# Whole-tile sums on VectorE for eighteen tiles, another order of the gelu's waits and new orders of all engines in a patch transformer block

### What is the reference?

```python
# x: (64, 12, 224, 224) f32; patches of 16 x 16, 196 tokens of width 192
pooled = x.reshape(B, 12, 14, 16, 14, 16).sum(axis=(3, 5))
h = einsum('bcij,ce->bije', pooled, channel_weights).reshape(B, 196, 192)
z = layernorm(h); q, k, v = split(z @ W_qkv + b_qkv)
h = h + softmax(q @ k.T / sqrt(192)) @ v
z = layernorm(h)
hid = gelu_tanh(z @ (w_fc * C0).T + b_fc * c0b)        # 768 wide
out = h + hid @ (w_proj * C1).T + b_proj * c1b
# C0, c0b, C1, c1b: masks that mix three widths and three ratios by alpha_e, alpha_r
```

### What was edited?

Tiles 0 to 17 are summed by one VectorE instruction of 1568 elements per partition in place of two of 784; tiles 18 to 23 stay halved. In `gelu` the wait for the hidden sum stays first for the first unit of a feed and comes last for the others, and the other two waits change places. All five engines have new orders, of which the diff shows the parts that are spoken of here: wqkv is loaded ahead of tile 0, and the load of tile 23 stands behind the stores of feed 0.

```diff
-HALVED = frozenset(range(0, 24))
+HALVED = frozenset(range(18, 24))
 SP_ORDER = (
-    ("load", 0), ("load_biases",), ("load_full",), ("load_wqkv",), ("load", 1), ("load", 2), ...
+    ("load_wqkv",), ("load_biases",), ("load_full",), ("load", 0), ("load", 1), ("load", 2), ...
...
-    ("load", 19), ("load", 20), ("load", 21), ("load", 22), ("load", 23), ("send", 0, 0), ("send", 0, 1),
+    ("load", 19), ("load", 20), ("load", 21), ("load", 22), ("send", 0, 0), ("send", 0, 1), ("load", 23),
 DVE_ORDER = (
...
-    ("reduce", 17, 1), ("reduce", 18, 0), ("norm1", 4), ("norm1", 5), ("reduce", 18, 1), ("reduce", 19, 0),
+    ("reduce", 17, 0), ("reduce", 18, 0), ("reduce", 18, 1), ("norm1", 4), ("norm1", 5), ("reduce", 19, 0),
...
-    ("maxima", 4), ("reduce", 22, 0), ("norm1", 6), ("maxima", 5), ("reduce", 22, 1), ("reduce", 23, 0),
+    ("maxima", 4), ("maxima", 5), ("norm1", 6), ("reduce", 22, 0), ("reduce", 22, 1), ("reduce", 23, 0),
...
             def gelu(f, t):
                 unit = HT * f + t
-                act.wait_ge(hidden_summed, unit + 1)
+                if t == 0:
+                    act.wait_ge(hidden_summed, unit + 1)
                 if unit >= H_BUFS:
+                    act.wait_ge(projected, 2 * (unit - H_BUFS + 1))
                     if unit - H_BUFS not in PLAIN_UNITS:
                         act.wait_ge(*split_done(unit - H_BUFS))
-                    act.wait_ge(projected, 2 * (unit - H_BUFS + 1))
+                if t > 0:
+                    act.wait_ge(hidden_summed, unit + 1)
```

More of the change, by code:

```diff
@@ L127 @@
 SP_ORDER = (
-    ("load", 0), ("load_biases",), ("load_full",), ("load_wqkv",), ("load", 1), ("load", 2), ("load", 3), ("load", 4),
+    ("load_wqkv",), ("load_biases",), ("load_full",), ("load", 0), ("load", 1), ("load", 2), ("load", 3), ("load", 4),
     ("load", 5), ("load", 6), ("load", 7), ("load_wfc",), ("load", 8), ("load", 9), ("load", 10), ("load", 11),
     ("load_wproj",), ("load", 12), ("load", 13), ("load", 14), ("load", 15), ("load", 16), ("load", 17), ("load", 18),
-    ("load", 19), ("load", 20), ("load", 21), ("load", 22), ("load", 23), ("send", 0, 0), ("send", 0, 1),
+    ("load", 19), ("load", 20), ("load", 21), ("load", 22), ("send", 0, 0), ("send", 0, 1), ("load", 23),
     ("send", 1, 0), ("send", 1, 1), ("send", 2, 0), ("send", 2, 1), ("send", 3, 0), ("send", 3, 1), ("send", 4, 0),
@@ L146 @@
-    ("reduce", 19, 1), ("join_out", 0), ("reduce", 20, 0), ("reduce", 20, 1), ("reduce", 21, 0), ("reduce", 21, 1),
-    ("maxima", 4), ("reduce", 22, 0), ("norm1", 6), ("maxima", 5), ("reduce", 22, 1), ("reduce", 23, 0),
-    ("reduce", 23, 1), ("context", 4), ("high_part", 1, 4), ("low_part", 1, 4), ("high_part", 1, 5), ("norm1", 7),
-    ("maxima", 6), ("scale_p", 7), ("context", 5), ("norm2", 4), ("maxima", 7), ("low_part", 1, 5), ("norm2", 5),
-    ("context", 6), ("join_out", 1), ("context", 7), ("norm2", 6), ("high_part", 2, 0), ("low_part", 2, 0),
@@ L151 @@
[L151 to L155, removed]
@@ L156 @@
-    ("low_part", 3, 5), ("low_part", 4, 0), ("high_part", 4, 1), ("low_part", 4, 1), ("high_part", 4, 2),
-    ("low_part", 4, 2), ("high_part", 4, 3), ("low_part", 4, 3), ("high_part", 4, 4), ("low_part", 4, 4),
-    ("high_part", 4, 5), ("low_part", 4, 5), ("join_out", 3), ("join_out", 4),
+    ("centre",), ("reduce", 0, 0), ("reduce", 1, 0), ("reduce", 2, 0), ("reduce", 3, 0), ("reduce", 4, 0),
+    ("reduce", 5, 0), ("norm1", 0), ("centre_basis",), ("norm1", 1), ("reduce", 6, 0), ("stack_g2",),
@@ new lines @@
+    ("reduce", 7, 0), ("maxima", 0), ("maxima", 1), ("reduce", 8, 0), ("reduce", 9, 0), ("context", 0),
+    ("reduce", 10, 0), ("norm1", 2), ("context", 1), ("reduce", 11, 0), ("stack_f",), ("norm1", 3), ("maxima", 2),
+    ("norm2", 0), ("norm2", 1), ("reduce", 12, 0), ("maxima", 3), ("reduce", 13, 0), ("reduce", 14, 0),
+    ("context", 2), ("context", 3), ("reduce", 15, 0), ("norm2", 2), ("norm2", 3), ("reduce", 16, 0),
+    ("reduce", 17, 0), ("reduce", 18, 0), ("reduce", 18, 1), ("norm1", 4), ("norm1", 5), ("reduce", 19, 0),
@@ new lines @@
+    ("reduce", 19, 1), ("join_out", 0), ("reduce", 20, 0), ("reduce", 20, 1), ("reduce", 21, 0), ("reduce", 21, 1),
+    ("maxima", 4), ("maxima", 5), ("norm1", 6), ("reduce", 22, 0), ("reduce", 22, 1), ("reduce", 23, 0),
+    ("reduce", 23, 1), ("high_part", 1, 4), ("context", 4), ("low_part", 1, 4), ("norm1", 7), ("maxima", 6),
+    ("scale_p", 7), ("context", 5), ("norm2", 4), ("high_part", 1, 5), ("low_part", 1, 5), ("maxima", 7),
+    ("norm2", 5), ("context", 6), ("join_out", 1), ("norm2", 6), ("context", 7), ("high_part", 2, 0),
@@ new lines @@
+    ("high_part", 2, 1), ("low_part", 2, 0), ("low_part", 2, 1), ("high_part", 2, 2), ("low_part", 2, 2),
+    ("high_part", 2, 3), ("low_part", 2, 3), ("high_part", 2, 4), ("norm2", 7), ("low_part", 2, 4),
+    ("high_part", 2, 5), ("low_part", 2, 5), ("scale_u", 7), ("high_part", 3, 0), ("high_part", 3, 1),
+    ("low_part", 3, 0), ("low_part", 3, 1), ("high_part", 3, 2), ("high_part", 3, 3), ("low_part", 3, 2),
+    ("low_part", 3, 3), ("high_part", 3, 4), ("join_out", 2), ("low_part", 3, 4), ("high_part", 3, 5),
@@ L159 @@
+    ("low_part", 3, 5), ("high_part", 4, 0), ("low_part", 4, 0), ("high_part", 4, 1), ("low_part", 4, 1),
+    ("high_part", 4, 2), ("low_part", 4, 2), ("high_part", 4, 3), ("low_part", 4, 3), ("high_part", 4, 4),
+    ("low_part", 4, 4), ("high_part", 4, 5), ("low_part", 4, 5), ("join_out", 3), ("join_out", 4),
 )
 PE_ORDER = (
-    ("warm", 4), ("idle", 3, 3), ("turn_cw",), ("idle", 3, 8), ("coefficients0",), ("queries_keys",), ("idle", 3, 8),
-    ("token_matrix",), ("idle", 3, 3), ("lane_matrix",), ("idle", 3, 6), ("coefficients1", 0), ("idle", 3, 6),
@@ L163 @@
[L163 to L197, removed]
@@ L198 @@
-    ("hidden", 3, 5), ("hidden", 4, 0), ("project_hi", 3, 3), ("project_lo", 3, 3), ("project_hi", 3, 4),
-    ("project_lo", 3, 4), ("add_resid", 4), ("hidden", 4, 1), ("hidden", 4, 2), ("project_hi", 4, 0),
-    ("project_hi", 3, 5), ("project_lo", 3, 5), ("hidden", 4, 3), ("project_lo", 4, 0), ("project_hi", 4, 1),
-    ("project_lo", 4, 1), ("hidden", 4, 4), ("hidden", 4, 5), ("project_hi", 4, 2), ("project_lo", 4, 2),
+    ("warm", 4), ("turn_cw",), ("coefficients0",), ("idle", 3, 8), ("queries_keys",), ("idle", 3, 8),
@@ new lines @@
+    ("token_matrix",), ("idle", 3, 3), ("lane_matrix",), ("idle", 3, 9), ("sum_rows", 0, 0), ("coefficients1", 0),
+    ("idle", 3, 6), ("sum_rows", 0, 1), ("idle", 3, 3), ("coefficients1", 1), ("idle", 3, 8), ("coefficients1", 2),
+    ("bases",), ("idle", 3, 1), ("sum_rows", 1, 0), ("sum_rows", 1, 1), ("idle", 3, 3), ("turn_basis",),
+    ("idle", 7, 1), ("idle", 3, 1), ("idle", 7, 1), ("gram_basis",), ("turn_phat", 0), ("idle", 3, 2), ("idle", 7, 4),
+    ("turn_phat", 1), ("idle", 3, 1), ("scores", 0), ("scores", 1), ("idle", 3, 1), ("idle", 7, 1), ("idle", 3, 3),
@@ new lines @@
+    ("idle", 7, 1), ("turn_probs", 0), ("idle", 7, 2), ("turn_probs", 1), ("weigh", 0), ("fold_f",), ("idle", 3, 1),
+    ("sum_rows", 2, 0), ("sum_rows", 2, 1), ("turn_u", 0), ("weigh", 1), ("idle", 3, 4), ("idle", 7, 3),
+    ("turn_u", 1), ("idle", 7, 1), ("idle", 3, 1), ("apply_g2", 0), ("turn_phat", 2), ("sum_rows", 3, 0),
+    ("sum_rows", 3, 1), ("idle", 7, 4), ("scores", 2), ("add_resid", 0), ("idle_into", 0, 2), ("apply_g2", 1),
+    ("idle_into", 0, 3), ("turn_phat", 3), ("turn_probs", 2), ("idle_into", 0, 2), ("scores", 3), ("idle_into", 0, 4),
@@ new lines @@
+    ("weigh", 2), ("turn_probs", 3), ("turn_uhat", 0), ("idle_into", 0, 1), ("turn_uhat", 1), ("idle_into", 0, 2),
+    ("weigh", 3), ("hidden", 0, 0), ("idle_into", 0, 1), ("hidden", 0, 1), ("idle_into", 0, 2), ("sum_rows", 4, 0),
+    ("hidden", 0, 2), ("turn_u", 2), ("turn_u", 3), ("project_hi", 0, 0), ("project_lo", 0, 0), ("apply_g2", 2),
+    ("apply_g2", 3), ("project_hi", 0, 2), ("hidden", 0, 3), ("idle_into", 0, 2), ("project_hi", 0, 1),
+    ("project_lo", 0, 1), ("hidden", 0, 4), ("hidden", 0, 5), ("project_lo", 0, 2), ("project_hi", 0, 3),
@@ new lines @@
+    ("turn_uhat", 2), ("sum_rows", 4, 1), ("turn_uhat", 3), ("sum_rows", 5, 0), ("sum_rows", 5, 1),
+    ("project_lo", 0, 3), ("idle_into", 0, 1), ("project_hi", 0, 5), ("project_hi", 0, 4), ("project_lo", 0, 4),
+    ("project_lo", 0, 5), ("hidden", 1, 0), ("hidden", 1, 1), ("add_resid", 1), ("idle_into", 1, 1), ("hidden", 1, 2),
+    ("turn_phat", 4), ("project_hi", 1, 1), ("turn_phat", 5), ("hidden", 1, 3), ("hidden", 1, 4), ("idle_into", 1, 1),
+    ("scores", 4), ("scores", 5), ("project_hi", 1, 2), ("sum_rows", 6, 0), ("sum_rows", 6, 1), ("project_hi", 1, 0),
@@ new lines @@
+    ("turn_probs", 4), ("project_lo", 1, 0), ("project_lo", 1, 1), ("project_lo", 1, 2), ("idle_into", 1, 1),
+    ("hidden", 1, 5), ("weigh", 4), ("turn_phat", 6), ("sum_rows", 7, 0), ("sum_rows", 7, 1), ("project_hi", 1, 3),
```

(55 more changed lines are left out.)

### What does the profiler show before the change?

The page is one execution under the profiler, slowest core; times in us unless marked ns, Lnnn a source line. Parts: engine busy times, 40 slices in busy tenths (PEclk is TensorE's granted clock), DMA queues, the critical chain, the costliest instruction groups (busy, mean ns, idle before and its releaser), DMA issues.

```text
span 107.0 us, 2149 instructions; the slowest of 8 cores (105.5 to 107.0 us)
## 1 busy us (share of the span) xinstructions
PE 99.1 (93%) x762; PEld 87.5 (82%) x762; DVE 81.1 (76%) x193; ACT 50.9 (48%) x129; POOL 55.3 (52%) x127
## 2 busy tenths in 40 slices
PE   5999999999999989999989996999999999999960
PEld 3359999998989768989989794897898788999950
DVE  1380467482869999989999998989787559888860
ACT  4001110002246100375994857799957794456460
POOL 8940000051339506989999999998377656100000
PEclk9999999999999999999999999999999999999999
DMA  3999999999999999999999999820000030001212
GB/s 58 313 215 282 314 321 299 312 335 316 237 338 391 307 311 311 310 362 325 317 326 328 324 338 352 299 82 3 0 0 6 0 113 0 0 3 75 44 41 75
DMA packets 5129, 22.42 MB, mean 210 GB/s; under 512 B 623, under 2 KB 1711, under 8 KB 5118
## 3 DMA queue, kind: packets, MB, share of 16 engines
q1 hardware_dynamic: 5092, 22.19, 65.4%
q10 hardware_dynamic: 26, 0.09, 0.4%
HBM read 21.08 MB, written 1.20 MB: 208 GB/s over the span
## 4 chain that ended last, share of the span: by engine, by line
DMA 39%; POOL 20%; PE 18%; DVE 10%; issue 5%; SPq 3%; ACT 1%; ACTq 0%; POOLq 0%
DMA xs<-x 39%; PE ps L624 16%; POOL h_lo L1145 7%; DVE pooled L538 7%; POOL inv_std L1111 3%; POOL inv_std L1135 2%; POOL uhat_split L446 1%; SPq L458 1%; POOL u_split L1130 1%; SPq L464 1%; POOL u_split L1126 1%; DVE neg_max L554 1%; POOL phat_split L435 1%; POOL uhat_split L450 1%; POOL phat_split L432 1%
## 5 line engine op out<-in xcount | busy, mean ns | idle before, releaser
L538 DVE TENSOR_REDUCE pooled<-xs 128x49 f32<-128x784 f32 x48 | 43.7, 960 | 7.7 <-DMA xs<-x 7.6
L624 PE MATMUL ps<-nothing 128*128 128x120 f32 (+1 forms) x230 | 39.0, 304 | 1.4 <-POOL nothing L1058 1.3
L624 PEld LDWEIGHTS ps<-nothing 128*128 128x128 f32 x230 | 30.8, 195 | 5.0 <-issue 3.3
L624 PE MATMUL ps<-h_hi,w_parts 128*128 128x392 f32 (+1 forms) x90 | 22.9, 324 | 0.0
L624 PE MATMUL ps<-h_lo,w_parts 128*64 128x392 f32 (+3 forms) x60 | 17.6, 315 | 0.0
L1111 POOL TENSOR_TENSOR inv_std<-var,minus_half 98x2 f32<-98x2 f32 x8 | 5.5, 698 | 22.9 <-DVE var L550 22.8
L1024 ACT ACTIVATE h_f<-ps 128x392 f32<-128x392 f32 (+1 forms) x30 | 12.8, 434 | 9.5 <-PE ps L624 6.8
L624 PEld LDWEIGHTS ps<-h_hi,w_parts 128*128 128x128 f32 x90 | 15.1, 190 | 0.5
L1145 POOL TENSOR_TENSOR h_lo<-h_f,h_hi 128x392 fp32r<-128x392 f32 x10 | 10.2, 1040 | 0.1
L624 PEld LDWEIGHTS ps<-h_lo,w_parts 128*64 128x64 f32 (+1 forms) x60 | 9.7, 163 | 0.4 <-POOL h_lo L1145 0.2
L624 PE MATMUL ps<-uhat_stack,f_stack 128*128 128x392 f32 (+1 forms) x30 | 9.3, 344 | 0.3 <-ACT h_hi L1026 0.3
(11 more groups left out here) (127 smaller groups left out, 154.4 us busy)
## 6 DMA issues: line engine op xcount, KB each, us to landing
xs<-x SPq DMA_DIRECT2D x24, 784.0 KB, 26.9
out<-out_a SPq DMA_DIRECT2D x3, 196.0 KB, 1.9
w0t<-wfc SPq DMA_DIRECT2D x1, 576.0 KB, 24.3
w_f<-wproj SPq DMA_DIRECT2D x1, 576.0 KB, 28.6
wqkv_sb<-wqkv SPq DMA_DIRECT2D x1, 432.0 KB, 7.1
out<-out_b SPq DMA_DIRECT2D x3, 98.0 KB, 3.8
out<-out_a SPq DMA_DIRECT2D x2, 98.0 KB, 1.7
out<-out_b SPq DMA_DIRECT2D x2, 49.0 KB, 2.1
```

What stands on the lines that cost most here:

```text
L538: dve.tensor_reduce(pooled[:, g, at], xs[:, g % XBUFS, at], AX.X, ALU.add).then_inc(reduced, 1)
L624: return pe.matmul(o, a, b, start=start, stop=stop)
```

### What were the times without the change?

| what | value |
|---|---|
| median time | 108.48 us |
| the profiled execution: its time, span of its slowest core | 108.78 us, 107.0 us |
| granted TensorE clock, by core | 0.992 to 1.000 |
| busy: TensorE, VectorE, ScalarE, GpSimd | 93%, 76%, 48%, 52% |
| chain that ended last | DMA 39%, GpSimd 20%, TensorE 18%, VectorE 10% |
| HBM read | 21.08 MB |

### Did it help?

Change in run time: -1.0%.

| | before | after |
|---|---|---|
| median time | 108.47 us (4 runs) | 107.62 us (4 runs, 107.22 to 112.94) |
| ratio to before, 95% interval | | 0.9898 (0.9854 to 0.9941): faster by 0.6 to 1.6 us |
| profiled execution: time, spans of its cores | 108.78 us, 105.5 to 107.0 us | 112.94 us, 104.2 to 105.5 us on seven cores, 111.1 us on core 4 |
| VectorE, instructions and busy time (page) | 193, 81.1 us | 175, 78.4 us |

The ratios leave out single executions far above the rest, here the one of 112.94 us. The medians lie 0.85 us apart, inside the interval of the ratio.

What follows compares the result with a forecast made beforehand. Transfers of x set the pace up to tile 11, then nearly full VectorE and GpSimd, finally dense TensorE; 108.48 us less 0.5 us for the joined sums of tiles 11 to 17 gave 108.0 us, range 106.8 to 109.1 us.

Steps and rivals of the forecast that it cites:

- The cost of a joined sum: VectorE's sum of a whole tile: about 1.68 us where two halves cost 1.75 us, 0.07 us saved a tile.
- Tiles 11 to 17 leave 0.5 us on the path: VectorE's joined sums behind the part paced by transfers: 0.5 us saved, counted in full only if new orders keep GpSimd fed.
- 0 to 0.2 us, outside the last dense stretch: Changed waits in gelu: one table load starts earlier, outside TensorE's last dense stretch, saving 0 to 0.2 us.
- open either way by about 0.8 us: New orders of TensorE and ScalarE: no work removed, effect on the gaps about 0.8 us either way.
- The load of tile 23 behind the stores: Strongest way to slower: load issued at 67.1 us, landing about 71.5; if feed 0 ends over 2 us later, about 109.2 us.

### Why was the prediction right, and where it was not?

The prediction was 108.0 us, from 106.8 to 109.1, with faster the likeliest; measured were 107.62 us, a ratio of 0.9898 (0.9854 to 0.9941). The direction and the range held, but the time was reached by another path than the forecast took: the 0.5 us that it counted on gave nothing, and what it put at nothing in the sum brought the gain. That the sum came near is luck.

**The main cause** is the new order of the last third, from about 73 us on, with the new order of the gelu's waits. The second half of the block is measured here as a stretch: from ScalarE's load of the gelu table for the first feed (feed 0) to its last out_a, the instruction that takes the first part of a feed's output, as the median of the cores of one profiled execution. With these two parts alone, the orders up to 73 us (the front) being the old ones and all sums halved, the stretch went from 50.94 to 50.08 us, where the whole change has 50.10 us, and the time to 0.9923 of before (0.9892 to 0.9954). The orders alone take 0.61 us off the stretch, the waits alone 0.45 us; together they save 0.86 us and not 1.06, so part of the saving is common to both. Which of the moved steps of the last third bring it was not run.

**The cost of a joined sum** was forecast as 1.68 us against 1.75 us for two halves. Measured: two in a row take 3.47 us and one alone 1.78 us, so one costs 1.69 us behind another. That step held: about 0.06 us a tile. The Trainium skill's page Vector Engine (DVE) Microarchitecture Reference, section 5.2 Measured stream behaviour on trn2, gives 1.0417 ns per column and some 75 ns per instruction. An estimate by that page is 1.71 us for a whole tile, and the trace, with 1.69 us, agrees within 0.02 us.

**"Tiles 11 to 17 leave 0.5 us on the path" is the step that failed.** VectorE was nearly full and stood in the chain of waits of core 6, the slowest, and the forecast took its saved time for time of the kernel. On core 2 of that same execution no sum is among the longest pieces of the chain. With the sums joined and every other step in its old order the kernel got slower, 1.0066 (1.0039 to 1.0094): a tile's sum now either goes whole ahead of a small urgent step or whole behind it, and there tile 13 went behind. Two whole tiles, 3.47 us, stood behind image 3's maxima where three halves, 2.71 us, had stood; the context and the variance of image 2 came some 0.7 us later, and the first feed's end with them, 13.26 us behind its table load in place of 12.59. In the new orders the first feed ends at 12.57 us all the same, and with the sums halved again in the new kernel the stretch is 50.08 us against 50.10 us: there the joined sums are worth nothing. What in the new orders takes up that lateness was not run by itself.

**The gelu's waits, "0 to 0.2 us, outside the last dense stretch"**, were sized too low: alone they took 0.45 us off the stretch. As forecast, 0.2 us of it come at the table load ahead of gelu 1,3 (unit 3 of feed 1). But 0.26 us more came behind the load of gelu 2,0 (unit 0 of feed 2), in the very stretch that the forecast excluded. And with the new orders up to 73 us the waits are no side matter: with the old waits the load there starts only when TensorE's projection is through, 1.15 us of idle time for ScalarE and 1.05 us for TensorE, and it comes 0.9 us later than in the kernel before; with the new waits it doesn't. The kernel with these old waits and the old orders behind 73 us took 1.0343 of before, 0.9 us of it by the late load, as the cores show that kept their clock, and most of the rest with a fallen clock. The Trainium skill's page ScalarE: Activation LUTs, section What ACT_TABLE_LOAD costs, gives 1283 ns for the load and 1380 ns for a drain. The trace has the 1.28 us, but with the new waits the activation starts 1.29 us after the load does and the load at once behind the copy ahead of it; no such drain is to be seen there. With the new waits the gelu itself began 1.1 us sooner there (19.79 us behind feed 0's load in place of 20.88 with the old ones, core 2).

**The new orders, "open either way by about 0.8 us"**: 0.61 us to the good for those of the last third. The size was foreseen; the sum put it at nothing, and it was the largest part of the gain. The new orders up to 73 us gained nothing that shows.

**The load of tile 23 behind the stores** was the way to slower: issued at 67.1 us, in 4.4 us later, with 1.5 us of room. The transfer was sized too short. On core 2 it was issued at 66.11 us and took 6.1 us, and VectorE summed tiles 22 and 23 without a wait, but with only some 0.3 us of room. On core 4 of the same execution the load took 7.0 us and was late by 0.51 us (VectorE, timeline):

```profile
72.86 1.84 DVE L532 TENSOR_REDUCE pooled<-xs 128x49 f32<-128x784 f32 x2 [0.51 <-DMA xs<-x]
```

TensorE waited for that sum (same core):

```profile
74.76 0.54 PE L618 MATMUL ps<-lanes,pooled 128*98 128x38 f32 x4 [0.42 <-DVE pooled L532]
```

and the windows that follow on that core show the clock at half (us, busy time of PE, PEld, DVE, ACT, POOL, granted clock, DMA share, GB/s):

```profile
74.00:76.00 2.00, 1.57 (x13) 1.42 (x12) 1.86 (x8) 1.99 (x5) 0.00 (x0) 0.94 0.00 0
76.00:78.00 2.00, 2.00 (x12) 1.88 (x12) 1.02 (x4) 0.64 (x3) 1.21 (x4) 0.50 0.00 0
```

That core needed 111.1 us where the seven others had 105.5 us or less. That the late tile made the clock fall is not shown, and one core speaks against it: in the kernel with the new orders up to 73 us and the old waits, tile 23 was 0.68 us late on core 3, and its clock stayed (VectorE's timeline and a window):

```profile
72.02 1.84 DVE L532 TENSOR_REDUCE pooled<-xs 128x49 f32<-128x784 f32 x2 [0.68 <-DMA xs<-x]
...
76.00:78.00 2.00, 2.00 (x20) 1.70 (x19) 1.44 (x8) 1.37 (x4) 1.59 (x5) 1.00 0.00 0
```

A single core with a mean granted clock below 0.98 is found only with the new orders up to 73 us: in one of four executions of the whole change, in one of ten with the new waits and the old orders behind 73 us, and on several cores at once in all seven with the old waits. It is in none of 49 executions of the kernel before and none of five with the new last third and the new waits alone. So these two parts give the gain, 107.51 us, without that risk as far as five executions can show it; what in the front brings the falls stays open, as the load was not moved back by itself.

**Open:** whether the new orders up to 73 us start feed 0 earlier. Its table load begins at 51.3 us in the mean of the four profiled kernels with them and at 51.7 us in the four with the old ones and halved sums, but cores of one execution lie 1 us and more apart, and the times don't show it: 0.9965 with these orders and the new waits against 0.9968 with the new waits alone. The whole change (0.9898) and the two parts alone (0.9923) differ by less than their intervals.

### What carries over to other kernels?

Merging two instructions saves a fixed part (here 0.06 us of 1.75), but it takes away a place where an urgent small step could go in between; on an engine whose small results others wait for, this can cost more than it saves (the kernel's last output came 0.67 us later, with one such place chosen so), and busy time doesn't show it. Where a table load, or anything else that needs no data, stands ahead of an instruction with several waits, look in the trace which of them holds the load, and order them so that one that is long fulfilled does; here it was the one that stands last in the program. Orders and waits are to be judged together: the same new orders up to 73 us lost 0.9 us with the old waits that they didn't lose with the new ones. A change made of several parts is to be taken apart before it is kept: two of the parts gave all of the gain that shows.
